# Time mix: the up-projections of four mixes side by side on strips of 32 rows, with five mix buffers

### Which function is being tuned?

```python
xa = _ln(x, ln1_w, ln1_b)
sx = jnp.concatenate([state[:, 1:2] - xa[:, :1], xa[:, :-1] - xa[:, 1:]], axis=1)
xxx = jnp.tanh((xa + sx * maa_x) @ maa_w1).reshape(b, l, 5, DM)      # DM = 32
xxx = jnp.einsum('blfd,fde->blfe', xxx, maa_w2)                       # the up-projections
xm = xa[:, :, None] + sx[:, :, None] * (maa_stack + xxx)              # the five mixes
xk, xw, xv, xr, xg = (xm[:, :, j] for j in range(5))
w = jnp.exp(-jnp.exp(time_decay + jnp.tanh(xw @ td_w1) @ td_w2)).reshape(b, l, h, s_)
r = (xr @ Wr.T).reshape(b, l, h, s_)
k = (xk @ Wk.T).reshape(b, l, h, s_)
v = (xv @ Wv.T).reshape(b, l, h, s_)
g = jax.nn.silu(xg @ Wg.T)
...
def step(s, rkvw):
    r_t, k_t, v_t, w_t = rkvw
    a = k_t[..., :, None] * v_t[..., None, :]
    out = jnp.einsum('bhi,bhij->bhj', r_t, u * a + s)
    s = a + w_t[..., :, None] * s
    return (s, out)
```

### What does the change do?

All five mixes get a buffer of their own. For the first four of the order (v, w, k, r), whose tanh inputs lie in four strips of 32 partitions, the up-projections are issued with the strip as the innermost loop, each into a bank of its own (`MB = FB + FA`): the first half of the features in slot 2, the second in slot 4. The fifth (g) follows in slot 7. VectorE makes the halves of the mixes in slots 3 to 6 and g in slot 8. The additions on GpSimd stand in units 3, 4, 6, 8 and 10 instead of 2, 3, 4, 9 and 11. The product of v moves from slots 8 and 9 to slots 9 and 10, its eviction from 9 and 10 to 10 and 11; the tail's mean, its subtraction and its square move one slot later, and so does `with_v(c - 1, 1)`. On TensorE, `coefficients(c - 1, 1)` now comes behind the front's work of slot 7.

```diff
-                mf = [tile(ctx, f"C_mix{i}", [P, KC, T]) for i in range(3)]
+                mf = [tile(ctx, f"C_mix{i}", [P, KC, T]) for i in range(NMIX)]
-                ORDER = (2, 1, 0, 3, 4)
+                ORDER, MB = (2, 1, 0, 3, 4), FB + FA
...
+                    def up_strips(b, c2, *freed):
+                        for i in range(4):
+                            PE.wait_ge(*freed[i])
+                        for c in range(2):
+                            m = 2 * c2 + c
+                            for i in range(4):
+                                r = slice(DM * ORDER[i], DM * ORDER[i] + DM)
+                                ins = PE.matmul(MB[i][:, c * T:(c + 1) * T], w2a[r, 0, m * P:(m + 1) * P], tx_t[r, 0, :], start=True, stop=True)
+                                if c == 1:
+                                    ins.then_inc(*w2mm.inc())
+                    def up_last(b, *freed):
                         for c2 in range(2):
                             PE.wait_ge(*freed[c2])
                             for c in range(2):
                                 m = 2 * c2 + c
+                                ins = PE.matmul(FA[c2][:, c * T:(c + 1) * T], w2b[0:DM, 0, m * P:(m + 1) * P], tx_t[0:DM, 1, :], start=True, stop=True)
                             ins.then_inc(*w2mm.inc())
...
                         elif s == 2:
                             PE.wait_ge(*tx(b + 1))
-                            up(b, 0, FB, xa_made(2 * b + 1), xa_made(2 * b + 2))
-                        elif s == 3:
-                            up(b, 1, FA, tx(b + 1), tx(b + 1))
-                        elif s == 6:
-                            up(b, 2, FA, mixed(10 * b + 3), mixed(10 * b + 4))
-                        elif s in (8, 9):
-                            c2 = s - 8
+                            up_strips(b, 0, xa_made(2 * b + 1), xa_made(2 * b + 2), tx(b + 1), tx(b + 1))
+                        elif s == 4:
+                            up_strips(b, 1, *[mixed(10 * b + i + 1) for i in range(4)])
+                        elif s == 7:
+                            up_last(b, mixed(10 * b + 7), mixed(10 * b + 8))
+                        elif s in (9, 10):
+                            c2 = s - 9
                             PE.wait_ge(*added(NMIX * b + 1))
-                            PE.wait_ge(*mixed(10 * b + 5 + c2))
+                            PE.wait_ge(*mixed(10 * b + 9 + c2))
                             plain_T(FA[c2], wv, mf[0], c2).then_inc(*mmp.inc())
...
-                        elif s == 15:
-                            up(b, 3, FA, *[veps(2 * o + c2 + 1) if o >= 0 else v_made(2 * b + c2 + 1) for c2 in range(2)])
...
-                        elif s == 19:
-                            up(b, 4, FA, mixed(10 * b + 7), mixed(10 * b + 8))
...
-                    MIX_AT = {3: 0, 4: 1, 7: 2, 16: 3, 20: 4}
+                    MIX_AT = {3: ((0, 0), (0, 1)), 4: ((0, 2), (0, 3)), 5: ((1, 0), (1, 1)), 6: ((1, 2), (1, 3)), 8: ((0, 4), (1, 4))}
...
-                    ADD_AT = {2: 0, 3: 1, 4: 2, 9: 3, 11: 4}
+                    ADD_AT = {3: 0, 4: 1, 6: 2, 8: 3, 10: 4}
```

More of the change, by code:

```diff
@@ L844, in plain_T @@
                         return ins
-                    def up(b, i, to, *freed):
-                        f = ORDER[i]
-                        w2, r = (w2a if f < 4 else w2b), slice(DM * (f % 4), DM * (f % 4) + DM)
+                    def up_strips(b, c2, *freed):
[9 more added lines that the diff above has]
+                    def up_last(b, *freed):
                         for c2 in range(2):
@@ L853, in up @@
                                 m = 2 * c2 + c
-                                ins = PE.matmul(to[c2][:, c * T:(c + 1) * T], w2[r, 0, m * P:(m + 1) * P],
-                                                tx_t[r, f // 4, :], start=True, stop=True)
+                                ins = PE.matmul(FA[c2][:, c * T:(c + 1) * T], w2b[0:DM, 0, m * P:(m + 1) * P], tx_t[0:DM, 1, :], start=True, stop=True)
                             ins.then_inc(*w2mm.inc())
@@ L872, in coefficients @@
                         else:
-                            PE.wait_ge(*(centred(2 * (c - 2) + 1) if c >= 2 else mixed(10 * c + 1)))
+                            PE.wait_ge(*(centred(2 * (c - 2) + 1) if c >= 2 else mixed(10 * c + 5)))
                         for i in range(2):
@@ L880, in coefficients @@
                         else:
-                            PE.wait_ge(*(centred(2 * (c - 2) + 2) if c >= 2 else mixed(10 * c + 2)))
+                            PE.wait_ge(*(centred(2 * (c - 2) + 2) if c >= 2 else mixed(10 * c + 6)))
                         PE.matmul(to[1][:, 0:T], byhead[:, :], rk_t[:, 2 * c2:2 * c2 + 2, :].rearrange("p c t -> p (c t)"),
@@ L909, in front @@
                             PE.wait_ge(*added(NMIX * b + 2))
-                            PE.wait_ge(*(cv(2 * b) if b else mixed(10 * b + 1)))
+                            PE.wait_ge(*(cv(2 * b) if b else mixed(10 * b + 5)))
                             for q in range(KC):
@@ L917, in front @@
                                 if c2:
-                                    PE.wait_ge(*(pv(2 * b) if b else mixed(10 * b + 2)))
+                                    PE.wait_ge(*(pv(2 * b) if b else mixed(10 * b + 6)))
                                 for c in range(2):
@@ L936, in front @@
                             PE.wait_ge(*(zn(2 * o + c2 + 1) if o >= 0 else w_log(2 * b + c2 + 1)))
-                            plain_T(FB[c2], wr, mf[0], c2).then_inc(*mmp.inc())
+                            plain_T(FB[c2], wr, mf[3], c2).then_inc(*mmp.inc())
                         elif s in (24, 25):
@@ L940, in front @@
                             PE.wait_ge(*added(NMIX * b + 5))
-                            PE.wait_ge(*mixed(10 * b + 9 + c2))
-                            plain_T(FA[c2], wg, mf[1], c2).then_inc(*mmp.inc())
+                            PE.wait_ge(*(veps(2 * o + c2 + 1) if o >= 0 else v_made(2 * b + c2 + 1)))
+                            plain_T(FA[c2], wg, mf[4], c2).then_inc(*mmp.inc())
                         elif s == 30:
@@ L959, in tail @@
                         c = b + 2
-                        if s == 5:
+                        if s == 6:
                             PE.wait_ge(*yev(2 * (b + 1)))
@@ L963, in tail @@
                                 if c < B:
-                                    PE.wait_ge(*mixed(10 * c + 1 + c2))
+                                    PE.wait_ge(*mixed(10 * c + 5 + c2))
                                 elif c == B:
@@ L1009, in pe_program @@
                                 tail(c - 2, s)
+                            if c < B:
+                                front(c, s)
                             if 1 <= c <= B and s == 7:
                                 coefficients(c - 1, 1)
-                            if c < B:
-                                front(c, s)
                             if c + 1 < B and s == 26:
@@ L1049, in front @@
                             ACTE.activation(tx_t[0:DM, 1, :], FA[1][0:DM, 0:T], ACT.Tanh).then_inc(*tx.inc())
-                        elif s in (9, 10):
-                            c2 = s - 9
+                        elif s in (10, 11):
+                            c2 = s - 10
                             if b:
@@ L1098, in tail @@
                     def tail(b, s):
-                        if s == 6:
+                        if s == 7:
                             ACTE.wait_ge(*centred(2 * b + 2))
@@ L1133, in dve_program, with mix @@
                 def dve_program():
[L1134 to L1146, removed]
+                    def mix(b, c2, i):
+                        f = ORDER[i]
+                        if b and c2 == 0:
+                            DVE.wait_ge(*mmp(8 * b if i == 2 else 8 * b - 1))
+                        DVE.wait_ge(*w2mm(10 * b + (4 * c2 + i + 1 if i < 4 else 9 + c2)))
+                        bank = MB[i] if i < 4 else FA[c2]
+                        for c in range(2):
+                            m = 2 * c2 + c
+                            ins = DVE.scalar_tensor_tensor(mf[i][:, m, :], bank[:, c * T:(c + 1) * T],
+                                                           stack[:, KC * f + m:KC * f + m + 1], sx[:, m, :], ALU.add, ALU.mult)
+                        ins.then_inc(*mixed.inc())
                     def shift(b):
@@ L1187, in front @@
                         if s in MIX_AT:
-                            mix(b, MIX_AT[s])
+                            for c2, i in MIX_AT[s]:
+                                mix(b, c2, i)
                         elif s == 23:
@@ L1274, in dve_program @@
                                 tail(c - 2, s)
-                            if 1 <= c <= B and s == 8:
+                            if 1 <= c <= B and s == 9:
                                 with_v(c - 1, 1)
@@ L1283, in add @@
                     def add(b, i):
-                        POOL.wait_ge(*mixed(10 * b + 2 * i + 2))
```

(3 more changed lines are left out.)

### Where does the old version spend its time?

How to read it: one execution, slowest core, us unless ns; L and a number is a source line. 1 busy time by engine, 2 the same in 40 slices (tenths; PEclk the granted TensorE clock), 3 DMA queues, 4 the chain that set the end, 5 groups by cost and what they waited for, 6 DMA issues and landing times. The chain is left out here.

```text
span 4571.5 us, 68948 instructions
## 1 busy us (share of the span) xinstructions
PE 3957.4 (87%) x24992; PEld 3214.5 (70%) x24992; DVE 2567.7 (56%) x5804; ACT 1771.1 (39%) x4451; POOL 2498.9 (55%) x2090
## 2 busy tenths in 40 slices
PE   5899987899698989989995699679888875999999
PEld 4777775798466666666663588567777754999998
DVE  4666665333378777787776566456666642121121
ACT  3666664332122222222222233246666643333332
POOL 2666665111288888888887466347777761111110
PEclk9999999999789988888886799889999987999999
DMA  4444443222445454444444322244444422000000
GB/s 120 113 122 121 117 117 91 86 87 67 108 112 137 119 132 121 123 137 119 130 113 103 101 65 67 78 103 112 116 110 117 112 72 95 19 28 19 29 19 19
DMA packets 312930, 431.54 MB, mean 94 GB/s; under 512 B 69808, under 2 KB 217776, under 8 KB 312592
## 3 DMA queue, kind: packets, MB, share of 16 engines
q1 hardware_dynamic: 305680, 401.96, 33.5%
q0 software_dynamic: 6912, 25.17, 1.4%
HBM read 267.64 MB, written 58.72 MB: 71 GB/s over the span
## 5 line engine op out<-in xcount | busy, mean ns | idle before, releaser
L1292 POOL TENSOR_TENSOR C_V<-C_S,C_rT 128x1024 f32<-128x1024 f32 x256 | 551.8, 2156 | 128.4 <-DVE C_S L1228 127.7
L657 POOL TENSOR_SCALAR A_s<-A_s,A_rsum 128x256 f32<-128x256 f32 x512 | 466.7, 928 | 234.6 <-DVE A_rsum L631 232.6
L657 POOL TENSOR_SCALAR E_s<-E_s,E_rsum 128x256 f32<-128x256 f32 x512 | 470.5, 935 | 227.2 <-DVE E_rsum L631 227.2
L1925 DVE TENSOR_TENSOR F_hp_lo<-F_h,F_hp_hi 128x512 fp32r<-128x512 f32 x128 | 88.5, 692 | 495.9 <-ACT F_hp_hi L1900 495.8
L455 ACT ACTIVATE E_s<-E_s,E_smin 128x256 f32<-128x256 f32 x512 | 256.2, 501 | 209.0 <-DVE E_smin L545 199.7
L455 ACT ACTIVATE A_s<-A_s,A_smin 128x256 f32<-128x256 f32 x512 | 256.1, 501 | 209.0 <-DVE A_smin L545 198.4
L1228 DVE TENSOR_TENSOR_SCAN C_S<-bank,C_K 128x512 f32<-128x512 f32 x256 | 311.3, 1216 | 40.2 <-POOL C_K L1302 25.6
L1217 DVE TENSOR_TENSOR C_V<-C_V,vbank 128x1024 f32<-128x1024 f32 x256 | 308.7, 1206 | 29.9 <-DMA C_V<-act_vT 29.9
L1302 POOL TENSOR_TENSOR C_K<-C_V 128x508 f32<-128x508 f32 x256 | 272.9, 1066 | 61.6 <-DVE C_V L1217 61.6
L954 PE MATMUL bank<-C_V,C_gather 128*32 128x256 f32 x2048 | 187.8, 432 | 90.7 <-DVE C_yT L1236 64.7
L545 DVE CUSTOM_DVE_ANT_0 E_s<-vbank,E_mb 128x256 f32<-128x256 f32 x512 | 194.5, 417 | 68.3 <-PE vbank L350 68.2
(11 more groups left out here) (390 smaller groups left out, 12457.6 us busy)
## 6 DMA issues: line engine op xcount, KB each, us to landing
C_V<-act_vT SPq DMA_DIRECT2D x256, 512.0 KB
A_Qs<-A_QKp_hi SPq DMA_DIRECT2D x128, 128.0 KB, 2.5
A_Ks<-A_QKp_hi SPq DMA_DIRECT2D x128, 128.0 KB, 2.5
E_Ks<-E_QKp_hi SPq DMA_DIRECT2D x128, 128.0 KB, 2.5
E_Qs<-E_QKp_hi SPq DMA_DIRECT2D x128, 128.0 KB, 2.6
A_raw<-in_ctx SPq DMA_DIRECT2D x16, 512.0 KB, 4.0
A_whole<-in_xT SPq DMA_DIRECT2D x16, 512.0 KB, 5.2
A_Qs<-A_QKp_lo SPq DMA_DIRECT2D x64, 128.0 KB, 2.6
```

The costliest lines, as they stand in the source:

```text
L657: POOL.tensor_scalar(sm[h % NS][:, t, :], sm[h % NS][:, t, :], rsum_t[:, t, h:h + 1], None, ALU.mult).then_inc(*normed.inc())
L1292: POOL.tensor_tensor(Vk[N % NV][:, :, :].rearrange("p j (t e) -> p j t e", e=2), Sx[N % NX][:, :, :, None].broadcast_to([P, JQ, TP, 2]), r ...
L1925: DVE.tensor_tensor(hp[n % NH][1][:, :, :], hf[n % 2][:, :, :], hp[n % NH][0][:, :, :].bitcast(F32), ALU.subtract).then_inc(*lo_h.inc())
```

### How fast was the old version?

| | |
|---|---|
| time, median of three runs | 4573.72 us |
| the profiled execution | 4573.21 us, span 4571.5 us |
| busy over the whole span | PE 3957.4, DVE 2567.7, ACT 1771.1, POOL 2498.9 us |
| one turn of the time mix, 1397 to 1475 us: busy | PE 69.11, DVE 62.39, ACT 20.35, POOL 67.87 us of 78.00 |
| granted TensorE clock in that turn | 0.90 of full speed |
| DMA in that turn | 128 GB/s, busy share 0.48 |
| VectorE's make of the mixes (L1144) | 320 instructions, median 475 to 476 ns |
| GpSimd's addition (L1285) | 80 instructions, mean 2179 ns, 174.3 us in all |

### Faster or slower?

Change in run time: +0.79%.

The changed kernel takes 4606.91 us (median of 4 runs, 4602.73 to 4612.19) against 4571.43 us for the kernel before in the same comparison. The ratio is 1.0079 with a 95% interval of 1.0056 to 1.0101: slower by some 36 us. The profiled execution took 4610.01 us.

What follows compares the result with a forecast made beforehand. Engines waiting for one another in program order, none full, were taken as the bound. A 3.3 us delay minus 1.56 us gave about 1.7 us a turn, some 28 us over 16 turns, less slack: 4596 us, range 4558 to 4628 us.

Steps and rivals of the forecast that it cites:

- TensorE's saved time mostly lengthens a wait: TensorE before the late reduction: up-projections taken out mostly lengthen an idle 3 us; strips would save up to 6 us a turn.
- About 3.3 us later: Two mixes moved early on VectorE delay the product of v, the variance, root and reciprocal by about 3.3 us.
- One mix of 1.56 us is gone ahead of the eviction of y: VectorE behind the reciprocal: one mix fewer before the eviction TensorE waits for, a gain of 1.56 us a turn.
- 3.3 - 1.56: Net per turn: early delay minus the late mix gone, about 1.7 us slower, some 28 us over 16 turns.
- a little for slack: Turn's end: a small unsized deduction from the some 28 us of loss over 16 turns.
- the other side: VectorE's 2.45 us idle before the reciprocal and GpSimd's spread additions absorb the delay: 1.5 us a turn less, 4550 us; faster 0.22.

### Why was the prediction right, and what its sum had wrong?

**Time.** 4596 us were forecast, 4558 to 4628 us, with slower as the likeliest; 4606.91 us were measured, slower than the kernel before (4571.43 us) by some 36 us.

**The main cause.** The r and the g mix, which the kernel before makes late in the turn, were made ahead of the product of v. In each turn that product starts 3.31 us later (12.60 to 15.91 us behind the first mix, means of 13 turns). Behind it, in program order, come the variance, ScalarE's root, the reciprocal (+2.26 us), the late eviction of y that TensorE waits for (+1.52 us) and the next turn (+2.67 us). With r and g put back into their late slots (up-projections, mixes and additions), and strips for the other three, buffers and the tail's slots left as in the change, v starts at 13.83 us and the time is 1.0012 (0.9996 to 1.0027) of the kernel before, where the change has 1.0079. With one of the two back it was 1.0056 (g) and 1.0050 (r). That r and g early is the cause is shown, for their parts on TensorE, VectorE and GpSimd together. That it works through the start of v's product is read from the traces: in the order of ten kernels the later start goes with the longer time, and in two of the 13 turns of the kernel before, where a stretch at a granted clock of 0.50 made v start 3.6 us later, the turn took 4.3 us longer than the others.

**"TensorE's saved time mostly lengthens a wait": right.** TensorE was busy 97 us less, and its waits for the second halves of the up-projections (5.48 us in the turn shown) and for the late eviction (4.87 us for 3.04 us) took it. Filling that last wait with work that nobody reads changed nothing (ratio 1.0081).

**"About 3.3 us later": right for the start by luck, too large further on, and the reason was incomplete.** The prediction took the delay to be VectorE's time for two mixes, both ahead of the tail's subtraction and of v's product. v does start 3.31 us later, but the number is not the length of two mixes. The same instruction time added early in the old order (55.1 us in all, two mixes made twice) moved v by 0.61 us and the kernel by some 6 us, because TensorE's own work set the start of v there and VectorE had room. In the new order VectorE's queue sets it. Ahead of the subtraction, which starts 5.5 us later, stand r's mix and k's as well (3.1 us), a scan (1.1 us) and a wait of 1.1 us for the second halves, which ran at a granted clock of 0.50; g's mix stands behind the subtraction, and v waits for it. r's share is plain: with g alone late v started at 15.40 us, with r late too at 13.83 us, 1.57 us earlier, the length of r's mix. Of the 3.31 us only 2.26 us are left at the reciprocal: 0.73 us less pass from v's start to the variance, since a reduction no longer stands between the halves of v's product, and 0.32 us less from there to the reciprocal.

**"One mix of 1.56 us is gone ahead of the eviction of y": mis-sized.** From the reciprocal to that eviction the turn gained 0.74 us on the mean (10.92 to 10.18 us). Where r's mix stood, the scan now waits for ScalarE's decay, 1.36 us in each of the 13 turns. With the mixes of r and g shortened by 2.1 us a turn in the kernel before, the time fell by some 15 us in 16 turns, about 0.9 us a turn (0.5 to 1.3 us by the interval): late room on VectorE is not worth its full length.

**The two errors offset each other, which was luck.** 3.3 - 1.56 gave 1.7 us a turn; up to the eviction the turn lost 2.26 - 0.74, about 1.5 us. The whole turn lost 2.34 us: 1.15 us came behind the eviction, where the prediction took off a little for slack, and 0.33 us was gained in the first microseconds. The 1.15 us have a standard error of 0.6 us and no cause was read for them. The outcome forecast as the other side, that waits take up the early delay, did not happen: the wait ahead of the reciprocal was 3.22 us before and 2.90 us after on the mean, so it took up 0.3 us.

**Left open.** Shortened r and g mixes lower the kernel before (ratio 0.9968) and the changed one (1.0047 from 1.0079) by the same share, so the cost of the change did not depend on their length. How the loss divides between VectorE's queue, the wait for the second halves and g's up-projection and addition was not separated.

### What carries over to other kernels?

On an engine that works in program order, early work costs what it delays behind it, and that need not be its length: find the head of the chain that the turn hangs on, here the product of v, and look at what the new order puts ahead of it. Some 3.4 us a turn of added VectorE time cost 0.14% where another engine set that head's start; an order that made the head wait for VectorE's whole queue cost 0.8%. Matmuls packed side by side shortened TensorE's own work; where TensorE then waited for the results to be taken up, nothing was gained.

### What was not expected of the hardware?

Matmuls in four strips of 32 rows run side by side: 16 records took 1.15 us, where 8 records of a single strip took 1.99 us, some 3.5 times as fast for the same number, both at a granted clock of 1.00. The order of issue did not matter: with the loops exchanged, so that neighbours share a strip, records of other strips still began 0.03 us after the first. The Trainium skill, page "TensorE: Matmul & The Clock Gate", Part 3 on packing small matmuls, says that tiles in different row groups overlap and gives 3.07 times for four tiles, and it says that matmuls start strictly in program order; the trace agrees with the first, and the starts it shows with the exchanged loops do not fit the second.

A VectorE instruction with two operands in SBUF took 1104 ns on the mean beside a busy GpSimd, one of the same shape with an operand in a bank 472 ns. The Trainium skill, page "SBUF — State Buffer", Summary: rules for kernel authors, says that of a VectorE instruction with two SBUF inputs and a GpSimd instruction that reads SBUF the second to issue is blocked until the first is done; the trace agrees, with 2.71 us for a pair that began 0.14 us behind the start of GpSimd's addition of 2.17 us.
